# Loads, orders and transpose buffers between cross-attention and self-attention in a Perceiver layer

**Profiler page.** One profiled execution on the slowest core, in us unless ns is written; L12 is line 12 of the kernel. 1 busy time (PEld: TensorE's weight loads), 2 busy tenths in 40 slices (PEclk: granted clock), 3 DMA queues, 4 the chain that ended last, 5 costly groups with the idle time before them and its releaser, 6 DMA issues.

```text
span 1590.9 us, 47821 instructions
## 1 busy us (share of the span) xinstructions
PE 1517.5 (95%) x17752; PEld 1252.5 (79%) x17752; DVE 1318.4 (83%) x1767; ACT 1266.1 (80%) x3078; POOL 939.6 (59%) x946
## 2 busy tenths in 40 slices
PE   6999999999999999999999999999989566999998
PEld 5787888888888888888888888888878445777776
DVE  7788888888988888888888898888888776767665
ACT  4888888888888888888888888888878655655554
POOL 5667787787877877878778787787775121000000
PEclk9999999999999999999999999999999787999999
DMA  4376656656556466555565655656656858555550
GB/s 179 75 138 109 138 115 136 140 110 138 124 122 143 107 137 136 120 134 115 135 141 109 138 128 120 141 108 136 134 105 130 165 137 248 201 203 199 208 205 27
DMA packets 460018, 220.22 MB, mean 138 GB/s; under 512 B 433840, under 2 KB 439984, under 8 KB 453184
## 3 DMA queue, kind: packets, MB, share of 16 engines
q1 hardware_dynamic: 459680, 219.26, 57.7%
q10 hardware_dynamic: 288, 0.27, 0.0%
HBM read 111.96 MB, written 0.56 MB: 71 GB/s over the span
## 4 chain that ended last, share of the span: by engine, by line
PE 83%; DVE 7%; DMA 4%; ACT 2%; issue 2%; POOL 2%; SPq 0%; POOLq 0%; DVEq 0%; ACTq 0%
PE ps_proj L1301 50%; PE ps_proj L1513 10%; PE ps_s L1351 8%; PE ps_o L1369 8%; PE ps_o L1536 5%; DMA pt_s<-p_s 3%; PE ps_proj L1330 1%; DVE p_s L943 1%; DVE cmax L930 1%; POOL ctx_s L416 1%; DVE wsp L1146 1%; DMA ctx_f<-ctxt_dram 1%; ACT prob L718 0%; PE ps_o L1271 0%; POOL p_s L495 0%
## 5 line engine op out<-in xcount | busy, mean ns | idle before, releaser
L1301 PE MATMUL ps_proj<-ctx_s,wk_s 128*128 128x256 f16 x4032 | 481.6, 273 | 4.1 <-ACT ps_proj L569 3.6
L1301 PE MATMUL ps_proj<-wv_s,ctx_s 128*128 128x256 f16 x4032 | 480.6, 273 | 1.9 <-ACT ps_proj L571 1.9
L1301 PEld LDWEIGHTS ps_proj<-ctx_s,wk_s 128*128 128x128 f16 x4032 | 380.5, 98 | 67.0 <-issue 24.6
L1301 PEld LDWEIGHTS ps_proj<-wv_s,ctx_s 128*128 128x128 f16 x4032 | 380.0, 98 | 63.8 <-issue 12.0
L416 POOL TENSOR_TENSOR ctx_s<-t_f,ctx_s 128x512 f16<-128x512 f32 x192 | 261.2, 1370 | 281.0 <-ACT ctx_s L517 281.0
L615 ACT ACTIVATE prob<-ps_s,nmax 128x256 f32<-128x256 f32 x776 | 356.5, 475 | 11.6 <-DVE nmax L937 11.2
L930 DVE TENSOR_REDUCE cmax<-ps_s 128x4 f32<-128x1024 f32 x194 | 237.4, 1224 | 125.1 <-PE ps_s L1351 124.9
L943 DVE SCALAR_TENSOR_TENSOR p_s<-prob,p_s 128x1024 f16<-128x1024 f32 x196 | 321.5, 1640 | 0.7 <-ACT p_s L626 0.7
L416 POOL TENSOR_TENSOR ctx_s<-ctx_f,ctx_s 128x512 f16<-128x512 f32 x144 | 215.9, 1499 | 11.4 <-ACT ctx_s L512 6.9
L626 ACT ACTIVATE p_s<-prob 128x1024 f16<-128x1024 f32 x196 | 206.7, 1055 | 8.0 <-DMA pt_s<-p_s 1.3
L1369 PE MATMUL ps_o<-v_s,pt_s 128*128 128x64 f16 x4704 | 172.3, 194 | 19.9 <-DMA pt_s<-p_s 19.7
(11 more groups left out here) (175 smaller groups left out, 1783.1 us busy)
## 6 DMA issues: line engine op xcount, KB each, us to landing
ctx_f<-ctxt_dram SPq DMA_DIRECT2D x48, 1024.0 KB, 5.6
wst<-w_dram SPq DMA_DIRECT2D x96, 512.0 KB, 4.8
pt_s<-p_s SPq DMA_TRANSPOSE x408, 3.1
w_in_f<-w_in_dram SPq DMA_DIRECT2D x3, 1024.0 KB, 5.5
tisa<-tisa_scores SPq DMA_DIRECT2D x12, 256.0 KB, 5.8
w_f<-wk_dram SPq DMA_DIRECT2D x2, 512.0 KB, 6.2
ctx_f<-ctxt_dram SPq DMA_DIRECT2D x2, 512.0 KB, 7.5
w_f<-wv_dram SPq DMA_DIRECT2D x1, 1024.0 KB, 10.9
```

The lines of the kernel that those rows point to most:

```text
L1301: ins = pe.matmul(ps_proj[:, bank(h, role), sub * QUARTER:(sub + 1) * QUARTER], lhsT, rhs, start=(fresh and sub == 0 and t == 0 and i == 0 ...
```

**Old kernel.**

- measured, median of 3: 1588.63 us
- profiled execution, its own time: 1592.57 us
- its span: 1590.9 us
- granted TensorE clock, mean: 0.982 of full speed
- PE / DVE / ACT / POOL busy: 95% / 83% / 80% / 59% of the span
- chain that ended last, PE's share: 83%

**Task.**

```python
x = x + xattn(layernorm(x), ctx, ctx, Wq, bq, Wk, bk, Wv, bv)     # softmax(q k^T / 8) v, 16 heads of 64
x = x + attn(layernorm(x), w_in, offsets, amplitudes, sharpness)  # 16 heads of 32, logits + TISA bias
x = x + ffn(layernorm(x), Wg, W1, W2, W3)                         # top-2 of 8 experts, silu(x W1) * (x W2) @ W3
# attn: proj = x @ w_in.T, split in k, v, q;  softmax(q k^T / sqrt(32) + bias[None]) v
```

**Change tried.** V's part of `w_in` is issued from ScalarE's queue in the step of chunk 47, in its first half, and no more from SP's; its float16 tiles are placed over the region of the `w_in` loads. `scores(LAST, 2)` goes ahead of `weigh(LAST - 1, 3)`. The two splits `w_in_lows(Q, ...)` go from behind the LayerNorm's end to before the last sum of cross-attention. Around the first quads the orders on TensorE, ScalarE and VectorE change. `pt2_s` has four buffers where it had two, with their semaphores; `weigh2` waits for the fourth `kq_low` only from pair 4 on.

```diff
--- before.py
+++ after.py
@@ -137,12 +137,13 @@
 
         w_in = ExitStack()
         w_in_f = [sb(f"w_in_f{i}", [P, DT, D], F32, w_in) for i in range(3)]
+        w_in_s = [None, None, None]
+        w_in_s[V] = [sb(f"w_in_s{V}{k}", [P, DT, D], F16, w_in) for k in range(2)]
         w_in.close()
         logit = sb("logit", [P, 4, 2 * T], F32)
         prob2 = sb("prob2", [P, 4, 2 * T], F32)
-        pt2_s = sb("pt2_s", [P, 2, 2, 8, P], F16)
-        w_in_s = [None, None, None]
-        for i in (V, Q, K):
+        pt2_s = sb("pt2_s", [P, 4, 2, 8, P], F16)
+        for i in (Q, K):
             w_in_s[i] = [sb(f"w_in_s{i}{k}", [P, DT, D], F16) for k in range(2)]
 
         tisa = sb("tisa", [P, H2, 3, P], F32)
@@ -176,7 +177,7 @@
         tisa_stored, tisa_loaded, wg_loaded = sem("tisa_stored"), [sem(f"tisa_loaded{e}") for e in range(DT)], sem("wg_loaded")
         w_in_loaded = [sem(f"w_in_loaded{i}") for i in range(3)]
         w_in_high, w_in_low = [sem(f"w_in_high{i}") for i in range(3)], [sem(f"w_in_low{i}") for i in range(3)]
-        turned2 = [sem(f"turned2{i}") for i in range(2)]
+        turned2 = [sem(f"turned2{i}") for i in range(4)]
         piece_loaded, out_stored = [sem(f"piece_loaded{i}") for i in range(4)], sem("out_stored")
         pool_step, ident_ready, sel_ready = sem("pool_step"), sem("ident_ready"), sem("sel_ready")
         dve_step, act_step = sem("dve_step"), sem("act_step")
@@ -324,7 +325,7 @@
                         sp.wait_ge(ctx_low, UNITS * (c + 2))
                         sp.sem_inc(may_load, 1)
                         load_chunk(c + 3, 1 - odd)
-                    for i, at, used in ((K, (NCH - 3, 0), LAST), (Q, (NCH - 2, 0), NCH), (V, (NCH - 2, 2), NCH)):
+                    for i, at, used in ((K, (NCH - 3, 0), LAST), (Q, (NCH - 2, 0), NCH)):
                         if isinstance(c, int) and (c, g) == at:
                             sp.wait_ge(ctx_low, UNITS * used)
                             sp.dma_start(w_in_f[i][:, :, :], w_in_dram[i]).then_inc(w_in_loaded[i], 16)
@@ -353,11 +354,13 @@
 
             def turn_p2(p):
 
-                if p >= 2:
-                    sp.wait_ge(pv2_done, 2 * (p - 1))
+                if p >= 4:
+                    sp.wait_ge(pv2_done, 2 * (p - 3))
+                elif p >= 2:
+                    sp.wait_ge(v2_done, 2)
                 for k, split in enumerate((p2_high, p2_low)):
                     sp.wait_ge(split, p + 1)
-                    sp.dma_start_transpose(pt2_s[:, p % 2, k, :, :], p2_s[:, p % 2, k, :]).then_inc(turned2[p % 2], 16)
+                    sp.dma_start_transpose(pt2_s[:, p % 4, k, :, :], p2_s[:, p % 2, k, :]).then_inc(turned2[p % 4], 16)
 
             for p in range(PAIRS):
                 turn_p2(p)
@@ -666,6 +669,8 @@
                             block_highs(c + 1, h, which, 1 - odd)
                     if isinstance(c, int) and c == NCH - 2:
                         if h == 0:
+                            act.wait_ge(ctx_low, UNITS * NCH)
+                            act.dma_start(w_in_f[V][:, :, :], w_in_dram[V]).then_inc(w_in_loaded[V], 16)
                             act.wait_ge(unit_done, units_through(2 * LAST))
                         w_in_highs(K, h)
                     if isinstance(c, int) and c == LOOP_END + 1:
@@ -723,7 +728,7 @@
 
                 act.wait_ge(exp2_done, p + 1)
                 if p >= 2:
-                    act.wait_ge(turned2[p % 2], 32 * (p // 2))
+                    act.wait_ge(turned2[(p - 2) % 4], 32 * ((p - 2) // 4) + 32)
                 act.activation(p2_s[:, p % 2, 0, :], prob2[:, 2 * (p % 2):2 * (p % 2) + 2, :].rearrange("p h c -> p (h c)"),
                                ACT.Copy).then_inc(p2_high, 1)
 
@@ -740,12 +745,14 @@
             kq_highs(1)
             for p in range(PAIRS):
                 exps2(p)
-                if p < 2:
-                    kq_highs(2 + p)
+                if p == 2:
+                    v2_highs(1)
                 p2_highs(p)
                 if p == 1:
+                    kq_highs(2)
                     v2_highs(0)
-                    v2_highs(1)
+                if p == 2:
+                    kq_highs(3)
             piece_highs(0, 0, range(3))
             act.wait_ge(wg_loaded, 16)
             act.activation(wg_s[0][:, :, :], wg_sb[:, :, :], ACT.Copy, scale=FW_SCALE).then_inc(wg_high, 1)
@@ -1075,14 +1082,14 @@
                 p_lows(LAST, 3)
                 last_o(0)
                 last_base(1)
+                w_in_lows(Q, 0)
+                w_in_lows(Q, 1)
                 link(last_o(1))
 
             cross_steps(dve, lambda c, odd: step(c, odd) if not isinstance(c, int) or c < LAST else last_step() if c == LAST else None)
 
 
             normalised(stream)
-            w_in_lows(Q, 0)
-            w_in_lows(Q, 1)
 
             def x_lows(i):
 
@@ -1150,14 +1157,16 @@
             w_in_lows(V, 0)
             w_in_lows(V, 1)
             kq_lows(0)
-            kq_lows(1)
             for p in range(PAIRS):
                 logits(p)
-                if p < 2:
-                    kq_lows(2 + p)
+                if p == 0:
+                    kq_lows(1)
                 if p == 2:
+                    kq_lows(2)
                     v2_lows(0)
+                if p == 3:
                     v2_lows(1)
+                    kq_lows(3)
             attended(0)
             piece_lows(0, 0, range(3))
             dve.wait_ge(wg_high, 1)
@@ -1404,8 +1413,8 @@
                 scores(LAST, 1, odd)
                 tisa_scores()
                 weigh(LAST - 1, 2, 1 - odd)
+                scores(LAST, 2, odd)
                 weigh(LAST - 1, 3, 1 - odd)
-                scores(LAST, 2, odd)
                 scores(LAST, 3, odd)
                 for g in range(NG):
                     weigh(LAST, g, odd)
@@ -1423,17 +1432,19 @@
             keep_busy(5)
             pe.wait_ge(x_split, 2)
 
-            def project_kq(e):
+            def project_kq(e, parts=(K, Q)):
 
                 if e == 0:
                     pe.wait_ge(w_in_low[K], 2)
                     pe.wait_ge(w_in_low[Q], 2)
                 for n, i in enumerate((K, Q)):
-                    for t in range(DT):
-                        for k, (a, b) in enumerate(THREE):
-                            ins = pe.matmul(KQ_BANK[e][:, n * T:(n + 1) * T], w_in_s[i][a][:, t, e * P:(e + 1) * P], x_s[b][:, t, :],
-                                            start=(t == 0 and k == 0), stop=(t == DT - 1 and k == 2))
-                ins.then_inc(kq_done, 1)
+                    if i in parts:
+                        for t in range(DT):
+                            for k, (a, b) in enumerate(THREE):
+                                ins = pe.matmul(KQ_BANK[e][:, n * T:(n + 1) * T], w_in_s[i][a][:, t, e * P:(e + 1) * P],
+                                                x_s[b][:, t, :], start=(t == 0 and k == 0), stop=(t == DT - 1 and k == 2))
+                if Q in parts:
+                    ins.then_inc(kq_done, 1)
 
             def project_v2(r):
 
@@ -1460,29 +1471,31 @@
 
             def weigh2(p):
 
-                pe.wait_ge(turned2[p % 2], 32 * (p // 2) + 32)
+                pe.wait_ge(turned2[p % 4], 32 * (p // 4) + 32)
                 if p == 0:
                     pe.wait_ge(v2_low, 2)
-                    pe.wait_ge(kq_low, DT)
+                if p % 4 == 0:
+                    pe.wait_ge(kq_low, 3 + p // 4)
                 for j in range(2):
                     g = 2 * p + j
                     for r in range(2):
                         for s in range(2):
                             for n, (a, b) in enumerate(THREE):
                                 col = r * QUARTER + (g % 8) * HD
-                                ins = pe.matmul(ps_s[:, g // 8, col:col + HD], pt2_s[:, p % 2, a, 4 * j + 2 * r + s, :],
+                                ins = pe.matmul(ps_s[:, g // 8, col:col + HD], pt2_s[:, p % 4, a, 4 * j + 2 * r + s, :],
                                                 v2_s[b][:, s * D + g * HD:s * D + (g + 1) * HD],
                                                 start=(s == 0 and n == 0), stop=(s == 1 and n == 2))
                     ins.then_inc(pv2_done, 1)
 
             project_kq(0)
-            project_kq(1)
+            project_kq(1, (K,))
             scores2(0)
+            project_kq(1, (Q,))
             project_kq(2)
+            project_v2(0)
+            scores2(1)
+            project_v2(1)
             project_kq(3)
-            project_v2(0)
-            project_v2(1)
-            scores2(1)
             weigh2(0)
             scores2(2)
             weigh2(1)
```

**After the run.** Run time stayed within half a per cent, down by 0.35%.

The changed kernel takes 1585.72 us (median of 8 runs, 1583.66 to 1587.12), the kernel before 1591.14 us in its 8 runs. The ratio is 0.9965, 95% interval 0.9955 to 0.9976: 5.6 us faster, where 9.6 (1588.63 to 1579) were forecast.

A forecast was written before the change was run, and what follows sets the result against it. TensorE was taken as the limit until 1240 us, then chains through DMA transposes, VectorE and ScalarE up to the first expert. Terms 2.2 + 1.4 + 6.3 = 9.9 us, from 1588.63 us, gave 1579 us, range 1575 to 1583.

The forecast's parts named there:

- Last chunk: Last chunk of cross-attention: V loaded sooner gives 1.5 us, third scores no longer behind the weighing 0.7; sum 2.2 us.
- Loads together: Near 1228 us: two 1 MB loads run together and hold up transposes while TensorE is the limit; no separate size.
- LayerNorm: Q's two splits move into VectorE's wait before the last sum, so the x_s split starts 1.4 us sooner.
- First quads: start: Start of self-attention: first exponentials 1.2 us sooner; scores of quad 1 at about 1289.6 instead of 1293.5.
- First quads and pairs: Self-attention: ScalarE's 3.13 us a pair, 1.8 us gap before exps2(4); last p_s copy near 1314.3, not 1320.9; 6.3 us.
- The last pairs: Later pairs of self-attention: ScalarE needs 3.13 us a pair, no longer held by transposes that wait for a weighing.
- The alternative of the forecast: Loads delay transposes, pairs stay bound by p_s's two buffers; some 4 us left, 1584.5 us; chance within 0.3%: 0.06.

**Why the prediction was right in direction and wrong in size.**

The forecast was 1579 us, 9.9 us faster by its sum; measured are 1585.72 us against 1591.14, a gain of 5.6 us (ratio 0.9965). About 3 us of it arose in the last chunk of cross-attention, 1.0 in the LayerNorm and 1.3 in self-attention, where 6.3 were forecast. (A weighing is the product with V, a split makes the high and low parts, a quad is four heads, and pairs of heads are numbered from 0.) Self-attention is where the forecast failed: it took the eight pairs of heads as ScalarE's work alone. The main cause of the missing 5.0 us is a wait that it had not priced. VectorE adds a constant to 4 columns of maxima for each pair, and this add stands still while GpSimd subtracts: it took 1.73 and 2.08 us for pairs 2 and 3 instead of 0.17. With the add left out of the changed kernel, the way from the first projection matmul of self-attention to the first expert matmul fell from 55.44 to 50.97 us, and the ratio to the kernel before from 0.9965 to 0.9935.

- **Last chunk (forecast 2.2 us, measured 3.96, less 0.88 ahead of it).** The mechanism was right: V's 1 MB no longer runs beside the transposes, which land in 3.2 us and not 4.8, and the scores of the third group of heads, moved ahead of a weighing that waits for transposes, are done in that wait. Both terms were too small. With V's load alone put back, the stretch to the first projection grew by 2.99 us (1.5 was forecast). With the order of the third scores alone put back it grew by 1.72 us (0.7 was forecast). TensorE then waits 3.90 us, comes back at a granted clock of 0.50 of 2.4 GHz (1.2 GHz), and takes 1.46 us for a weighing instead of 0.87. Five traces with both parts as changed span 1.1 us in this stretch, so the second figure may be as low as 0.7, and in one of the five the clock fell although the scores were early.
- **Loads together (named only among the ways it could fail).** Q's and V's loads meet in chunk 47, where TensorE is the limit, and cost 0.88 us there in the traces compared, 0.2 to 0.9 over all traces. With V's load put back that loss is gone, and the net value of moving the load is 2.1 to 2.5 us.
- **LayerNorm (forecast 1.4 us, measured 1.03).** The mechanism was right, the term a little large: the splits of Q now run in VectorE's wait ahead of the last sum of cross-attention. This was read from the traces and not run by itself.
- **First quads: start (forecast about right).** The first exponentials of self-attention were to come 1.2 us sooner against the projections, and came 1.06 sooner (8.40 us after the first projection matmul, not 9.46); scores of the second group of four heads came 5.0 us sooner (11.60 us after it, not 16.64), where 3.9 was forecast.
- **First quads and pairs: the step that failed (forecast 6.3 us, measured 1.31).** The forecast said that behind the first pairs ScalarE needs 3.13 us a pair, for its exponentials and the copy behind them, is no longer held by transposes, and has one gap of 1.8 us. It had no term for VectorE's add, though the kernel before already had one of 1.75 us, for pair 3, with exponentials waiting 2.26 us behind it. The new orders put two long adds on the chain, for pairs 2 and 3. Behind the second one stand the low part of V, the first weighing, the scores of the third quad (1.47 us at half clock) and the logits, so exponentials of pair 4 wait 2.59 us. The copy of pair 4 came 30.50 us after the first projection matmul; counted back from the forecast's last copy, near 36.4, it should have come near 27.0. Without the add it came at 25.89. With the orders of the first quads alone put back the stretch is 56.82 us: a head start of 6.1 us on the logits of pair 2 is worth 1.38 us at the end.
- **The last pairs: a second error in the same term.** From the copy of pair 4 to that of pair 7 the forecast has three times 3.13, 9.39 us. It was 11.15 us, and 10.97 before, 10.83 without the add. A copy waits until the transposes of two pairs earlier have read its buffer, one of two: ScalarE's waits for transposes were 1.8 us in total before and 2.0 after. The forecast had them gone with four buffers of transposed pairs, but these are other buffers. With two instead of four of them put back the stretch is 0.42 us longer, which is within what traces of the same code differ.
- **A match that is luck.** Without the add the last copy came at 36.72 us, next to the forecast's 36.4. Two errors cancel there: the pairs up to the fourth ran 1.1 us ahead of the forecast, and the last ones took 1.4 us more than it said.
- **The alternative of the forecast** gave 1584.5 us, near the measured 1585.72, and was true in parts: the two loads met, and the last pairs are held by the two buffers of the copies. It left the add out too, and that transposes alone keep the end falls: without the add the last copy started 4.9 us sooner, and the waits for transposes went from 2.0 to 1.7 us.

Open is what the add cost in the kernel before, which was not run without it; all eight adds took 4.17 us there and 5.01 us in the changed kernel.

The add reads and writes SBUF while GpSimd's subtraction reads two SBUF operands. The Trainium skill, "SBUF — State Buffer", section "Who interferes with whom", says that such a `tensor_scalar` on VectorE can claim a pair of ports shared with GpSimd, that whoever comes second is blocked for the whole of the other's instruction, and that a `tensor_reduce` does not contend. The trace agrees: the long adds end with the subtraction, and the `tensor_reduce` of pair 7 keeps its 1.22 us although it runs wholly beside one:

```profile
1306.31 2.12 POOL L498 TENSOR_TENSOR p_s<-prob,p_s 128x1024 f16<-128x1024 f32 x1 [0.93 <-ACT p_s L732]
...
1306.86 1.22 DVE L1130 TENSOR_REDUCE nmax<-logit 128x4 f32<-128x1024 f32 x1
```

**What to carry to other kernels.**

An instruction's length in a quiet stretch is not its price once an order moves: look for a small instruction whose longest time is far over its median (here 0.17 and 2.08 us), see which engine's instruction it ends with, and ask where the new order puts the two. A head start that is given to one stage counts only up to the next such meeting; here 6.1 us became 1.4. Price each buffer of a ring by itself: more buffers for the transposed pairs did nothing for the copies, which wait for their own two. Where an engine waits for transposes, give it work that is ready: it gets that work done, and TensorE may keep its clock over the shorter waits (it did in four of five traces).

**What was not expected of the hardware.**

- VectorE's add on 128x4 float32 elements, SBUF to SBUF, stood still for up to 1.9 us beside a GpSimd subtraction of 128x1024. When its start was moved into another subtraction, the add of pair 4 went from 0.17 to 1.75 us.
- Three transposes took a median of 4.8 us to land beside a 1 MB load (5.3 in the run with that load put back), and 3.2 us without it, although the load was issued from the same queue 1.6 us ahead of the first of them.
- A wait of 3.90 us cost TensorE the clock for the matmuls behind it (1.46 us for 24 of 64 columns, against 0.87); waits of 1.49 and 2.34 us in the changed kernel, with scores between them, did not, and its next one, of 2.54 us, did. The length of the wait does not settle it: in the run with the third quad's scores ahead of the first weighing, a wait of 1.53 us in the same place was followed by 1.46 us too.
